# First local attention: the next batch's tokens split into halves by GpSimd and turned by DMA transposes

## The chip, the cores and the metric

One core of a Trainium2 chip runs the whole program. The metric is the device time of one execution in microseconds. The kernel before takes 3689.03 us in the median of three runs (3686.04 to 3690.8).

## What is computed

Two decoder layers on x of 4 x 1024 tokens and 512 features, each of an attention, a cross attention and a feed-forward part, every one with a layer norm in front and a residual behind. The change touches the first part alone, an attention in which each token looks at 33 neighbours:

```
x = x + _L0_attn_ref(_layernorm(x, axis=-1), L0_attn_w_qkv, L0_attn_b_qkv, L0_attn_w_out, L0_attn_b_out)
...
WINDOW = 33
PAD = WINDOW // 2
qkv = x @ w_qkv.T + b_qkv
qkv = qkv.reshape(b, s, NUM_HEADS, 3 * HEAD_DIM).transpose(0, 2, 1, 3)
q, k, v = jnp.split(qkv, 3, axis=-1)
...
scores = jnp.einsum('bhsd,bhswd->bhsw', q, k_win) / jnp.sqrt(jnp.asarray(HEAD_DIM, dtype=q.dtype))
attn = jax.nn.softmax(scores, axis=-1)
ctx = jnp.einsum('bhsw,bhswd->bhsd', attn, v_win)
ctx = ctx.transpose(0, 2, 1, 3).reshape(b, s, HIDDEN)
return ctx @ w_out.T + b_out
```

## The kernel before

Six stages follow one another, each with its own buffers and a barrier behind it: window attention (the part above), block attention, expert feed-forward, band attention, cross attention and an fp8 feed-forward. Every fp32 matrix is held as two fp16 halves, high and low, and a product is three matmuls (`TERMS`).

`window_attention` goes through four batches of 1024 tokens (8 tiles of 128). The code of each engine is written out by hand in its own block (`sp` is SyncE, whose queue issues the DMAs, `pool` GpSimd, `pe` TensorE, `act` ScalarE, `dve` VectorE), and semaphores join them. A batch b has three parts:

- The projections (`project`, 24 items): v, q and k from `n.xt`, the normalized tokens with features on the partitions, in two halves. ScalarE evicts each item into `full` (q and k) and takes the high half, VectorE subtracts the low one. The rows of v go to DRAM and come back by windows, which SyncE issues (`next_rows`, L926 and L930).
- The heads (`LocalHeads.tensor`, `scalar`, `vector`): 11 tiles of 96 queries, two steps (units of 8 heads) per tile. In a step TensorE makes the scores (mask matmul L674, L680), VectorE the maxima (L787), ScalarE eight exponentials (L766); TensorE turns the probabilities (L699), ScalarE (L779) and VectorE (L808) evict them as halves, TensorE weighs v (L728), VectorE normalizes (L795, L797). After every second step the output of a tile is turned and split in the same way (an "out" group).
- The out projection (`out_projection_tensor`, L552), the residual sum (L565), and with `stream_rows` on SyncE the stores, the turning of the next stage's tokens (`tokens_turn`, L267, a DMA transpose) and the loads of the next batch's residual rows.

Beside the heads of batch b the tokens of batch b+1 are prepared. GpSimd normalizes a tile of rows into `n.xn`, which has two slots (`norm_rows_gpsimd`, L357 and L358). In steps 4, 6, ..., 18 the heads have one more group, a "tokens" group: TensorE flips the tile's four 128x128 blocks into a PSUM bank (L703), ScalarE copies the bank to the high half of `n.xt` (L779), and VectorE subtracts to the low half (L808). The steps are given by `norm_steps`, and GpSimd waits for the flip of tile t before it writes tile t+2 (`wait_tokens_turned`). The last batch has no tokens groups (`ahead` is false there).

```
tokens = [("tokens", self.norm_steps.index(step), 0)] if ahead and step in self.norm_steps else []
...
elif kind == "tokens":
    pe.wait_ge(self.n.xn_ready, NT * (b + 1) + index + 1)
    for k in range(KC):
        last = pe.transpose(bank[:, k * P:(k + 1) * P], self.n.xn[:, index % 2, k * P:(k + 1) * P],
                            self.consts.ident[:, :])
```

Of the kernel before, what the change touches and what calls it, by code (L numbers as in the profile page):

```python
# [14 lines left out]
F16 = mybir.dt.float16  # L15
# [327 lines left out]
def norm_rows_gpsimd(pool, n, b, wait_turned=None, behind=None):  # L343

    for t in range(NT):
        if t == 0:
            pool.wait_ge(n.rstd_ready, b + 1)
        elif t >= 2:  # L350
            if wait_turned is None:
                pool.wait_ge(n.xn_transposed, NT * b + t - 1)
            else:
                wait_turned(t - 2)


        pool.tensor_tensor(n.pool_fence[:, t:t + 1], n.consts.eps[:, 0:1], n.consts.eps[:, 0:1], ALU.add)  # L357
        pool.tensor_scalar(n.xn[:, t % 2, :], n.x[:, t, :], n.mv[:, t, 0:1], n.rstd[:, t:t + 1],  # L358
                           ALU.subtract, ALU.mult).then_inc(n.xn_ready, 1)
        if behind is not None:  # L360
            behind(t)
# [477 lines left out]
def window_attention(nc, consts, psum, x_in, x_out, dram):  # L839
    stack, sb, sem = scoped(nc)  # L840
    with stack:
# [5 lines left out]
        def bias_loads(sp):  # L847
# [20 lines left out]
        mask_filled = sem("wa_mask_filled")  # L868
        projected, proj_hi, proj_lo = sem("wa_projected"), sem("wa_proj_hi"), sem("wa_proj_lo")
        local = LocalHeads(nc, sb, sem, "wa", n, NW, QW, 1, mask,  # L870
                           lambda p, r, g, tile: qt[p][r, g, tile * QW:tile * QW + P], kt, v, ot,
                           norm_steps=[2 * t + 4 for t in range(NT)])
        o = OutProjection(ot=ot, wo=wo, projected=sem("wa_out_projected"), bias=bo[:, :], biased=sem("wa_biased"))
        k = Tokens(sb, sem, "wa", n, dram["ba_tokens"], scale=DH ** -0.5, slots=3)
        full = sb("wa_full", [P, 2, 512], F32)
        bias_scaled, full_ready = sem("wa_bias_scaled"), sem("wa_full_ready")

        qscale = 1.0 / (WS * DH ** 0.5)
        QK_ITEMS = 2 * KC * 2
# [27 lines left out]
        with nc.Block() as block:  # L907
            @block.sync
            def _(sp):
                def next_rows(b, follows):  # L910
                    if follows:
                        sp.wait_ge(n.xn_ready, NT * (b + 1))
                        for t in range(NT):
                            sp.dma_start(n.x[:, t, :], tokens_in(x_in, b + 1, t)).then_inc(n.x_loaded[t], 16)
                    if b >= 1:
                        sp.wait_ge(v_loaded, 16 * NW * b)
                    else:
                        edges = v_all[:, :, 0, :, :].rearrange("p q h d -> p q (h d)")
                        sp.wait_ge(zeroed, 5)
                        for first, last in ((0, HALF_WIN), (HALF_WIN + S, PADDED)):  # L920
                            sp.dma_start(v_rows[first:last, :, :],
                                         edges[0:last - first, :, :]).then_inc(v_edges, 16)
                        sp.wait_ge(v_edges, 32)
                    for t in range(NT):
                        sp.wait_ge(proj_lo, ITEMS * b + 2 * t + 1)
                        sp.dma_start(v_rows[HALF_WIN + t * P:HALF_WIN + (t + 1) * P, :, :],  # L926
                                     v_stage[:, :, :, :].rearrange("p q h d -> p q (h d)")).then_inc(v_stored, 16)
                    sp.wait_ge(v_stored, 16 * NT * (b + 1))
                    for win in range(NW):
                        sp.dma_start(v_all[:, :, win, :, :].rearrange("p q h d -> p q (h d)"),  # L930
                                     v_rows[win * QW:win * QW + P, :, :]).then_inc(v_loaded, 16)

                for t in range(NT):
                    load_residual(sp, n, x_in, 0, t)
                stream_rows(sp, n, x_in, x_out, k, before=next_rows)

            @block.gpsimd
            def _(pool):
                for part in range(2):
                    for edge in (slice(0, HALF_WIN), slice(HALF_WIN + S, PADDED)):  # L940
                        pool.memset(n.xt[part][:, :, edge], 0.0).then_inc(pads_ready, 1)
                for part in range(2):
                    for edge in (slice(0, HALF_WIN), slice(HALF_WIN + S, PADDED)):
                        pool.memset(kt[part][:, :, edge], 0.0)
                    pool.memset(qt[part][:, :, S:SQ], 0.0)
                    pool.memset(local.pt[part][:, :, :, :, QW:P], 1.0)
                pool.memset(v_all[:, :, 0, :, 0:DH], 0.0).then_inc(zeroed, 1)
                pool.memset(v_all[:, 0, 0, :, DH:VC], 1.0).then_inc(zeroed, 1)
                pool.memset(v_all[:, 1, 0, :, DH:VC], 0.0).then_inc(zeroed, 1)
                pool.memset(v_stage[:, 0, :, DH:VC], 1.0).then_inc(zeroed, 1)  # L950
                pool.memset(v_stage[:, 1, :, DH:VC], 0.0).then_inc(zeroed, 1)
                pool.memset(mask[:, :], 0.0).then_inc(mask_filled, 1)
                pool.wait_ge(mask_filled, 1)

                by_head = mask[:, :].rearrange("p (g c) -> p g c", c=P)
                pool.affine_select(out=by_head, in_=by_head, compare_op=ALU.is_ge, fill=MASKED, base=0,
                                   pattern=[[0, 4], [1, P]], channel_multiplier=-1).then_inc(mask_filled, 1)
                pool.wait_ge(mask_filled, 2)
                pool.affine_select(out=by_head, in_=by_head, compare_op=ALU.is_ge, fill=MASKED,
                                   base=2 * HALF_WIN, pattern=[[0, 4], [-1, P]], channel_multiplier=1).then_inc(ready, 1)  # L960
                pool.wait_ge(rows_loaded, 32)
                pool.tensor_scalar(bqk[:, 0, :], bqk[:, 0, :], DH ** -0.5, 1.0, ALU.mult, ALU.mult).then_inc(bias_scaled, 1)
                for b in range(B):
                    out_bias_gpsimd(pool, n, o, b)
                    if b + 1 < B:
                        norm_gpsimd(pool, n, b + 1)
                        norm_rows_gpsimd(pool, n, b + 1, lambda t: local.wait_tokens_turned(pool, b, t))
                    tokens_gpsimd(pool, k, b)

            @block.tensor  # L970
            def _(pe):
                pe.wait_ge(pads_ready, 4)

                def project(b, i):
                    if i >= 8:
                        pe.wait_ge(proj_lo, ITEMS * b + i - 7)
                    elif i == 4:

                        pe.wait_ge(proj_lo, ITEMS * b + 1)
                    bank = psum[:, item_bank(i), :]  # L980
                    if v_tile(i) is None:
                        item_at = qk_item(i)
                        m, half = (item_at % (2 * KC)) // 2, item_at % 2
                        wt = wq if item_at < QK_ITEMS // 2 else wk
                        cols = slice(HALF_WIN + half * 512, HALF_WIN + half * 512 + 512)
                        for j, (c, (p, q)) in enumerate((c, term) for c in range(KC) for term in TERMS):
                            last = pe.matmul(bank, wt[p][:, c, m * P:(m + 1) * P], n.xt[q][:, c, cols],
                                             start=(j == 0), stop=(j == 3 * KC - 1))
                        last.then_inc(projected, 1)
                    else:  # L990
                        cols = slice(HALF_WIN + v_tile(i) * P, HALF_WIN + (v_tile(i) + 1) * P)
                        for c in range(KC):
                            for p, q in TERMS:
                                pe.matmul(bank, n.xt[p][:, c, cols], wv[q][:, c, :],
                                          start=(c == 0 and (p, q) == (0, 0)), stop=False)

                        pe.matmul(bank, consts.ones[:, 0:P], bv[:, :],
                                  start=False, stop=True).then_inc(projected, 1)

                def sequence(b, ahead):  # L1000
                    for i in range(ITEMS):
                        project(b, i)
                    pe.wait_ge(proj_lo, ITEMS * (b + 1))
                    pe.wait_ge(ready, 1)
                    pe.wait_ge(v_loaded, 16 * NW * (b + 1))
                    local.tensor(pe, b, ahead)
                    out_projection_tensor(pe, n, o, b)

                pe.wait_ge(n.xt_lo, NT)
                sequences(pe, sequence)  # L1010
# [1578 lines left out]
```

## Time and profile before

| what | value |
|---|---|
| median of three runs | 3689.03 us |
| the profiled execution | 3689.56 us |
| its span | 3687.8 us |
| TensorE matmul busy | 3077.8 us (83%) |
| VectorE busy | 2698.4 us (73%) |
| ScalarE busy | 2332.4 us (63%) |
| GpSimd busy | 1058.7 us (29%) |
| mean granted TensorE clock | 0.928 of full |

All times of the trace are microseconds from the start of the span. The shares are means over six stages with different limits, and the stage of this change, window attention, lies between 38 and 740 us. So the views of the trace are to be read in stretches of that stage. PE is the matmul side of TensorE, PEld its weight loads, DVE VectorE, ACT ScalarE, POOL GpSimd, SPq the queue of SyncE.

### The profile page before, as it was taken

The page shows a single profiled execution, that of the slowest core. Times are in us where ns is not written, and L with a number is a line of the kernel's source. Part 1 is how long each engine was busy: PE and PEld are TensorE (multiplying, and loading weights), DVE is VectorE, ACT ScalarE, POOL GpSimd, SP SyncE. Part 2 cuts the span into 40 slices and gives each one's busy share as a digit, 9 for nine tenths or more (in the row PEclk, how much of TensorE's full clock was granted, in tenths as well). Part 3 has the DMA queues.
Part 4 walks back from the last instruction along what each step waited for, and adds up shares of the span by engine and source line. Part 5 has one row for each costly group of instructions (what it writes and reads, how often), then busy time and mean ns, then how long its engine had stood idle before and what let it go on. Part 6 is the DMA issues. An engine that isn't in the chain of part 4 may idle for free. (4 is left out here: it accounts for less than half of the span.)

```text
span 3687.8 us, 77444 instructions
## 1 busy us (share of the span) xinstructions
PE 3077.8 (83%) x30696; PEld 1830.7 (50%) x30836; DVE 2698.4 (73%) x4017; ACT 2332.4 (63%) x4361; POOL 1058.7 (29%) x1854
## 2 busy tenths in 40 slices
PE   6999999878998755899688878998799879998823
PEld 3647474555665443444345544555455545555411
DVE  4848483777897665444379888888788888889788
ACT  3838374676786534333268877778777777788534
POOL 2232322156537235233122222222222222222122
PEclk9999999988998877999899999999999999999956
DMA  4050504266265375344399999999999999999843
GB/s 156 21 170 2 171 14 136 65 221 203 77 183 164 100 255 192 93 128 123 104 208 194 195 202 202 202 198 191 213 196 198 194 214 195 199 201 196 161 153 129
DMA packets 1346682, 591.77 MB, mean 160 GB/s; under 512 B 1181202, under 2 KB 1267858, under 8 KB 1343764
## 3 DMA queue, kind: packets, MB, share of 16 engines
q1 hardware_dynamic: 1342292, 570.03, 70.0%
q0 software_dynamic: 4032, 16.78, 1.2%
q8 instruction: 247, 4.05, 0.4%
q14 instruction: 111, 0.91, 0.1%
HBM read 183.63 MB, written 109.45 MB: 79 GB/s over the span
## 5 line engine op out<-in xcount | busy, mean ns | idle before, releaser
L2259 DVE SCALAR_TENSOR_TENSOR ca_halves<-ca_probs,ca_inv,ca_halves 128x1024 f16<-128x1024 f32 x512 | 655.1, 1279 | 138.8 <-ACT ca_halves L2187 132.0
L2187 ACT ACTIVATE ca_halves<-ca_probs,ca_inv 128x1024 f16<-128x1024 f32 x512 | 586.1, 1145 | 151.6 <-DMA ca_pt<-ca_halves 145.9
L2253 DVE TENSOR_REDUCE ca_neg_max<-banks 128x1 f32<-128x1024 f32 x512 | 623.1, 1217 | 65.2 <-PE banks L2056 63.5
L2179 ACT ACTIVATE ca_probs<-banks,ca_neg_max 128x1024 f32<-128x1024 f32 x512 | 567.7, 1109 | 82.0 <-DVE ca_neg_max L2253 79.3
L2056 PE MATMUL banks<-ca_kt,ca_qt 64*128 64x512 f16 x3072 | 388.7, 387 | 102.3 <-ACT ca_probs L2179 100.8
L2022 POOL TENSOR_SCALAR ca_inv<-ca_total 128x1 f32<-128x1 f32 x512 | 97.6, 191 | 1225.5 <-ACT ca_probs L2179 1225.5
L2076 PE MATMUL banks<-ca_pt,ca_v 128*64 128x256 f16 x6144 | 392.1, 278 | 18.4 <-DMA ca_pt<-ca_halves 18.4
L2076 PEld LDWEIGHTS banks<-ca_pt,ca_v 128*64 128x64 f16 x6144 | 322.3, 111 | 120.2 <-issue 104.6
L2025 POOL TENSOR_TENSOR ca_inv<-ca_inv,ca_minus_one 128x1 f32<-128x1 f32 x512 | 280.4, 548 | 42.6
L2056 PEld LDWEIGHTS banks<-ca_kt,ca_qt 64*128 64x128 f16 x3072 | 133.7, 95 | 297.5 <-issue 121.3
L2037 PE MATMUL banks<-ca_ct,ca_w 128*128 128x512 f16 x768 | 180.9, 386 | 53.0 <-DVE ca_kt L2233 29.5
L2045 PE MATMUL banks<-ca_w,ca_ct 128*128 128x128 f16 x3072 | 189.4, 223 | 30.1 <-issue 16.7
L2045 PEld LDWEIGHTS banks<-ca_w,ca_ct 128*128 128x128 f16 x3072 | 179.3, 100 | 53.7 <-issue 44.9
L766 ACT ACTIVATE wa_probs<-banks,wa_neg_max 128x128 f32<-128x128 f32 x704 | 191.7, 406 | 14.9 <-DVE wa_neg_max L787 14.9
L766 ACT ACTIVATE ba_probs<-banks,ba_neg_max 128x256 f32<-128x256 f32 (+1 forms) x512 | 196.1, 492 | 4.8 <-DVE ba_neg_max L787 4.0
L2097 PE MATMUL banks<-ca_wo,ca_ot 128*128 128x512 f16 x768 | 173.9, 381 | 12.6 <-issue 7.4
L2037 PE MATMUL banks<-ca_xt,ca_w 128*128 128x512 f16 x768 | 177.5, 381 | 2.9 <-DVE ca_qt L2233 2.7
L808 DVE TENSOR_TENSOR ba_pt<-banks,ba_pt 128x512 f16<-128x512 f32 x240 | 154.9, 683 | 28.1 <-ACT ba_pt L779 27.5
L787 DVE TENSOR_REDUCE ba_neg_max<-banks 128x4 f32<-128x1024 f32 (+1 forms) x128 | 146.8, 1148 | 37.8 <-PE banks L680 37.8
L779 ACT ACTIVATE ba_pt<-banks 128x512 f16<-128x512 f32 x240 | 134.9, 629 | 32.7 <-PE banks L699 31.0
L2037 PEld LDWEIGHTS banks<-ca_ct,ca_w 128*128 128x128 f16 x768 | 71.0, 99 | 154.1 <-DVE ca_kt L2233 44.7
L699 PE MATMUL banks<-ident,ba_probs 128*128 128x128 f32 x960 | 141.7, 290 | 6.7 <-ACT ba_probs L766 3.8
(303 smaller groups left out, 5635.7 us busy)
## 6 DMA issues: line engine op xcount, KB each, us to landing
ca_w<-ca_w_parts SPq DMA_DIRECT2D x32, 768.0 KB, 5.6
wa_v<-v_rows SPq DMA_DIRECT2D x44, 264.0 KB, 4.6
v_rows<-wa_v_stage SPq DMA_DIRECT2D x32, 264.0 KB, 2.2
wa_x<-in_x SPq DMA_DIRECT2D x32, 256.0 KB, 5.2
wa_ring<-in_x SPq DMA_DIRECT2D x32, 256.0 KB, 3.8
x_after_window_attention<-wa_ring SPq DMA_DIRECT2D x32, 256.0 KB, 3.3
ba_tokens<-wa_tok_turned SPq DMA_DIRECT2D x32, 256.0 KB, 3.7
ba_xt<-ba_tokens SPq DMA_DIRECT2D x32, 256.0 KB, 7.4
```

The costliest lines, as they stand in the source:

```text
L766: act.activation(self.probs[:, u % 2, j, g, k0:], self.psum[:, 2 * (u % 2) + j, g * width + k0:(g + 1) * width], ACT.Exp, bias=self.neg_ma ...
L808: dve.tensor_tensor(lo, self.bank(group, f), hi, ALU.subtract).then_inc(self.flip_lo, 1)
L2025: pool.tensor_tensor(inv[:, at], inv[:, at], minus_one[:, :], ALU.pow).then_inc(inverted, 1)
L2037: last = pe.matmul(psum[:, bank, :], w[:, turn % 2, m, p, k, :], source, start=(j == 0), stop=(j == 3 * KC - 1))
L2045: last = pe.matmul(psum[:, bank, cols], ct[p][:, k, t * P:(t + 1) * P], w[:, turn % 2, 2, q, k, :], start=(j == 0), stop=(j == 3 * KC - 1))
L2056: last = pe.matmul(psum[:, 2 * ((2 * step + h) % SLOTS) + half, :], qt[a][p][r, t * P:(t + 1) * P], kt[a][q][r, half * HALF:(half + 1) * H ...
L2076: last = pe.matmul(psum[r, OUT_BANK, 0:2 * P], v[turn % 2][q][:, kb, r], pt[:, first:first + 2, h, NT * p + kb, :], start=(kb == 0 and (p, ...
L2097: last = pe.matmul(psum[:, SPARE, :], ot[p][:, (PAIRS * b + pair) % OT_SLOTS, t * P:(t + 1) * P], wo[q][:, pair, :], start=((pair, p, q) = ...
L2179: act.activation(probs[:, slot, :], scores(i), ACT.Exp, bias=neg_max[:, slot:slot + 1], accum_out=total[:, slot:slot + 1]).then_inc(exped, 1)
L2187: act.activation(halves[:, slot, 0, :], probs[:, slot, :], ACT.Copy, scale=inv[:, slot:slot + 1]).then_inc(split_hi, 1)
L2253: dve.tensor_reduce(out=neg_max[:, slot:slot + 1], in_=scores(i), axis=X_AXIS, op=ALU.max, negate=True).then_inc(maxed, 1)
L2259: dve.scalar_tensor_tensor(out=halves[:, slot, 1, :], in0=probs[:, slot, :], scalar=inv[:, slot:slot + 1], in1=halves[:, slot, 0, :], op0= ...
```

## The change

The tokens groups are gone from the heads (no `norm_steps`). After each normalized tile GpSimd rounds it to fp16 (high half) and subtracts (low half), with the tokens still on the partitions. Both go to `full`, the buffer that ScalarE uses for q and k in the projections and that is free beside the heads; it is read as two slots of two halves. SyncE then issues two DMA transposes per tile, one for each half, from there to `n.xt`. They are queued behind the loads of v and ahead of the stores of the residual rows. TensorE waits for the last transposes of both slots before it projects the next batch. GpSimd waits for the end of the projections before the first two tiles (`full` is in use until then), and for the transposes of tile t-2 before it fills a slot again.

```diff
         local = LocalHeads(nc, sb, sem, "wa", n, NW, QW, 1, mask,
-                           lambda p, r, g, tile: qt[p][r, g, tile * QW:tile * QW + P], kt, v, ot,
-                           norm_steps=[2 * t + 4 for t in range(NT)])
+                           lambda p, r, g, tile: qt[p][r, g, tile * QW:tile * QW + P], kt, v, ot)
...
+        def next_halves(t):
+            return full[:, t % 2, :].bitcast(F16).rearrange("p (q c) -> p q c", q=2)
+        def next_done(b, t):
+            return 32 * (NT // 2 * b + t // 2 + 1)
...
+                    if follows:
+                        sp.wait_ge(projected, ITEMS * (b + 1))
+                        for t in range(NT):
+                            sp.wait_ge(next_high, NT * b + t + 1)
+                            sp.wait_ge(next_low, NT * b + t + 1)
+                            for p in range(2):
+                                sp.dma_start_transpose(n.xt[p][:, :, HALF_WIN + t * P:HALF_WIN + (t + 1) * P],
+                                                       next_halves(t)[:, p, :]).then_inc(next_turned[t % 2], 16)
...
+                def halves_of(b, t):
+                    if t >= 0:
+                        if t < 2:
+                            pool.wait_ge(proj_lo, ITEMS * (b + 1))
+                        else:
+                            pool.wait_ge(next_turned[t % 2], next_done(b, t - 2))
+                        pool.wait_ge(n.xn_ready, NT * (b + 1) + t + 1)
+                        pool.tensor_scalar(next_halves(t)[:, 0, :], n.xn[:, t % 2, :], 1.0, 1.0,
+                                           ALU.mult, ALU.mult).then_inc(next_high, 1)
+                        pool.wait_ge(next_high, NT * b + t + 1)
+                        pool.tensor_tensor(next_halves(t)[:, 1, :], n.xn[:, t % 2, :], next_halves(t)[:, 0, :],
+                                           ALU.subtract).then_inc(next_low, 1)
+                def rows_free(b, t):
+                    pool.wait_ge(next_low, NT * b + t + 1)
...
-                        norm_rows_gpsimd(pool, n, b + 1, lambda t: local.wait_tokens_turned(pool, b, t))
+                        norm_rows_gpsimd(pool, n, b + 1, lambda t: rows_free(b, t), lambda t: halves_of(b, t - 1))
+                        halves_of(b, NT - 1)
...
+                    if b >= 1:
+                        for slot in range(2):
+                            pe.wait_ge(next_turned[slot], next_done(b - 1, NT - 1))
```

ScalarE in the heads of the first batch, over two steps (one tile of queries), first before the change and then with it (`wa_probs` are the exponentials, `wa_pt` the turned probabilities, `wa_ot` the turned output, `wa_xt` the next tokens):

```order
L766 ACTIVATE wa_probs<-banks,wa_neg_max 128x128 x8
L779 ACTIVATE wa_pt<-banks 128x4x96 x2
L779 ACTIVATE wa_xt<-banks 128x4x128
L766 ACTIVATE wa_probs<-banks,wa_neg_max 128x128 x8
L779 ACTIVATE wa_pt<-banks 128x4x96 x2
L779 ACTIVATE wa_ot<-banks 128x4x96
```

```order
L766 ACTIVATE wa_probs<-banks,wa_neg_max 128x128 x8
L779 ACTIVATE wa_pt<-banks 128x4x96 x2
L766 ACTIVATE wa_probs<-banks,wa_neg_max 128x128 x8
L779 ACTIVATE wa_pt<-banks 128x4x96 x2
L779 ACTIVATE wa_ot<-banks 128x4x96
```

Each pair of steps loses the copy to `wa_xt`, eight per batch in three batches; TensorE loses four flips and VectorE one subtraction at the same places.

SyncE's queue in the first batch, between the projections and the first residual stores, as a piece of the difference (`v_rows` is v in DRAM, `wa_full` holds the halves):

```order
-L926 DMA v_rows<-wa_v_stage 128x2x528 x8
-L930 DMA wa_v<-v_rows 128x2x528 x11
+L935 DMA v_rows<-wa_v_stage 128x2x528 x8
+L939 DMA wa_v<-v_rows 128x2x528 x11
+L947 DMA_TRANSPOSE wa_xt<-wa_full 128x4x128 x16
 L421 DMA x_after_window_attention<-wa_ring 128x512 x2
 L267 DMA_TRANSPOSE wa_tok_turned<-wa_tok_halves 128x8x128
```

Sixteen transposes come between the loads of v and the first stores, in three of the four batches; no other row of this queue moves.

## Rows read from the trace of the kernel before

**Rows 1.** Stretches, heads of the four batches: window, length, busy us (instructions) per engine.
```profile
core 0: us, PE busy (x) PEld busy (x) DVE busy (x) ACT busy (x) POOL busy (x), PEclk, DMA share, GB/s
...
108.87:189.22 80.35, 72.81 (x1333) 60.02 (x1351) 70.92 (x139) 71.79 (x239) 19.80 (x18) 0.98 0.01 3
...
281.66:363.43 81.77, 75.12 (x1332) 61.50 (x1351) 70.94 (x139) 71.90 (x239) 19.80 (x18) 0.94 0.01 3
...
455.06:537.32 82.26, 75.61 (x1332) 61.77 (x1351) 70.82 (x139) 72.09 (x239) 19.80 (x18) 0.92 0.01 2
...
628.13:704.73 76.60, 68.98 (x1301) 56.60 (x1319) 65.05 (x121) 67.91 (x231) 0.00 (x0) 0.98 0.01 3
```

**Rows 2.** Stretches, steady part of the heads, first and last batch.
```profile
129.87:163.00 33.13, 32.61 (x611) 27.59 (x620) 32.25 (x61) 33.12 (x111) 11.22 (x11) 1.00 0.01 3
...
645.17:694.33 49.16, 48.24 (x952) 40.46 (x963) 46.55 (x88) 48.84 (x169) 0.00 (x0) 1.00 0.01 3
```

**Rows 3.** Timeline of TensorE, mask matmuls two steps apart: start, length, what.
```profile
143.10 0.38 PE L674 MATMUL banks<-wa_mask,ident_b 128*128 128x512 bf16 x1
...
149.72 0.38 PE L674 MATMUL banks<-wa_mask,ident_b 128*128 128x512 bf16 x1
...
645.86 0.38 PE L674 MATMUL banks<-wa_mask,ident_b 128*128 128x512 bf16 x1
...
652.01 0.38 PE L674 MATMUL banks<-wa_mask,ident_b 128*128 128x512 bf16 x1
```

**Rows 4.** Instructions of the token groups: ns min/median/max; one tile's flips from the timeline.
```profile
L779 ACT ACTIVATE wa_xt<-banks x24: 597/597/597, 129.8 to 523.8; 128x512 f16<-128x512 f32 x24
L808 DVE TENSOR_TENSOR wa_xt<-banks,wa_xt x24: 678/680/681, 131.0 to 525.0; 128x512 f16<-128x512 f32 x24
...
142.42 0.64 PE L703 MATMUL banks<-ident,wa_xn 128*128 128x128 f32 x4
```

**Rows 5.** Stretch at the beginning of the second batch's heads.
```profile
281.00:291.00 10.00, 7.77 (x84) 5.65 (x87) 5.29 (x15) 4.83 (x17) 6.34 (x6) 0.55 0.01 2
```

**Rows 6.** GpSimd: timeline of the first batch's normalization, and forms by tile.
```profile
111.97 0.19 POOL L357 TENSOR_TENSOR wa_pool_fence<-eps 128x1 f32<-128x1 f32 x1
...
163.17 2.07 POOL L358 TENSOR_SCALAR wa_xn<-wa_x,wa_mv,wa_rstd 128x512 f32<-128x512 f32 x1
195.49 0.19 POOL L210 TENSOR_TENSOR wa_tok_rstd<-wa_tok_mv,eps 128x1 f32<-128x1 f32 x1 [30.25 <-DVE wa_tok_mv L203]
...
L1185 POOL TENSOR_SCALAR ba_cw<-ba_cw x32: 608/617/630, 815.0 to 1195.7; 128x512 f16<-128x512 f32 x32
...
L1189 POOL TENSOR_TENSOR ba_cw<-ba_cw x32: 1152/1158/1171, 816.4 to 1197.1; 128x512 f16<-128x512 f32 x32
```

**Rows 7.** SyncE's queue in the first batch, and the transposes by tile.
```profile
86.64 6.43 SPq L930 DMA_DIRECT2D wa_v<-v_rows  x11
...
194.49 2.92 SPq L421 DMA_DIRECT2D x_after_window_attention<-wa_ring  x2
...
L267 SPq DMA_TRANSPOSE wa_tok_turned<-wa_tok_halves x32: 1243/1330/2079, 200.7 to 734.8; - x32
...
DMA to landing us min/median/max: 2.5/3.8/6.0
...
L1998 SPq DMA_TRANSPOSE ca_pt<-ca_halves x512: 1441/2299/5817, 1871.4 to 3485.2; - x171
```

**Rows 8.** Second batch's projections: waits behind the stores of v, timelines.
```profile
240.17 0.60 ACT L1030 ACTIVATE wa_v_stage<-banks 128x512 f16<-128x512 f32 x1 [20.59 <-DMA v_rows<-wa_v_stage]
...
241.56 2.76 PE L994 MATMUL banks<-wa_wv,wa_xt 128*128 128x512 f16 x12 [1.73 <-DVE wa_v_stage L1049]
```

**Rows 9.** Block attention: the stretch, and VectorE's subtraction by tile.
```profile
752.00:1240.00 488.00, 451.00 (x5903) 310.62 (x5962) 400.54 (x765) 367.13 (x860) 249.89 (x277) 0.92 0.49 158
...
L808 DVE TENSOR_TENSOR ba_pt<-banks,ba_pt x240: 677/680/693, 758.7 to 1244.0; 128x512 f16<-128x512 f32 x120
```

More of the change, by code:

```diff
@@ L876, in window_attention @@
         bias_scaled, full_ready = sem("wa_bias_scaled"), sem("wa_full_ready")
+        next_high, next_low = sem("wa_next_high"), sem("wa_next_low")
+        next_turned = [sem(f"wa_next_turned{i}") for i in range(2)]
+        def next_halves(t):
+            return full[:, t % 2, :].bitcast(F16).rearrange("p (q c) -> p q c", q=2)
+        def next_done(b, t):
+            return 32 * (NT // 2 * b + t // 2 + 1)
         qscale = 1.0 / (WS * DH ** 0.5)
```

## Prediction

> **What bounds the kernel now.** I read four views in this order. First the busy time in stretches: the stage "window attention" does four batches, one after the other, and each has a part with the attention heads (scores, exponentials, turns, weighing). It takes 80.35, 81.77 and 82.26 us in the first three batches and 76.60 us in the last [rows 1]. The last batch differs from the others in just what this change is about: no batch follows it, so no next tokens are normalized, turned and split beside its heads.
>
> Second, the same view inside the heads, where the pace is steady. In the first batch ScalarE is busy for 33.12 of 33.13 us, VectorE for 32.25, TensorE for 32.61. In the last batch ScalarE has 48.84 of 49.16 us, VectorE 46.55, TensorE 48.24 [rows 2]. TensorE's busy time is modelled and overlaps, so I don't call it full. ScalarE is the engine with no idle time in either: it sets the pace.
>
> Third, the timeline of TensorE, where each step of the heads opens with the mask's matmul. Two steps (one tile of queries) take 149.72 - 143.10 = 6.62 us with a token tile in them, and 652.01 - 645.86 = 6.15 us without one [rows 3]. So a token tile costs 0.47 us of pace, although ScalarE's copy of it takes 0.597, VectorE's subtraction 0.680, and TensorE's four flips some 0.64 [rows 4]; the rest is taken up by overlap between instructions on the engines.
>
> Fourth, the queues that shall take the work over, GpSimd and SyncE: they are below.
>
> **The change, part by part.** The times are set against the profiled execution, 3689.56 us with a span of 3687.8; the median of the three runs is 3689.03, so 0.5 lower.
>
> Removed: in three batches, 8 token groups each: four TensorE flips, one ScalarE copy, one VectorE subtraction. The three engines lose them together, and the last batch shows the heads without them. The saving by steps is 8 x 0.47 = 3.8 us a batch; by whole stretches of the undisturbed first and last batch it is 80.35 - 76.60 = 3.75 [rows 1]. I take 3.75. The second and third batches are 1.4 and 1.9 us longer than the first; their first ten us run at a lower granted clock (0.55 in the second batch, that is, mostly at the 1.2 GHz level [rows 5]), before the first token step, and I leave that as it is. The sum is 3 x 3.75 = 11.25 us. Ends: all of ScalarE's copy would be 8 x 0.597 x 3 = 14.3 us; nothing at all would be 0.
>
> Added on GpSimd: per tile a rounding to fp16 and a subtraction. This trace has both forms elsewhere, 0.617 and 1.158 us [rows 6]. With the fence of 0.19 and the normalization of 2.07 [rows 6] a tile takes 4.04, with the gaps after each wait some 4.2; eight make 34 us. GpSimd begins at 112 us in the first batch and then needs nothing of TensorE, so it is through at about 146 to 150, where it now ends at 165.2 [rows 6], since it is now paced by the flips. Its next work (the rstd of the out projection's tokens) is first wanted at 195.5. Cost: nothing, covered by 45 us of slack.
>
> Added on SyncE and the DMA engines: 16 transposes of 128x512 a batch, queued behind the loads of v (last one issued at 93 us) and ahead of the first store of the residual at 194.49 [rows 7]. A transpose of twice that size holds the queue for 1.33 us and lands 3.8 us after issue [rows 7]. By that, two per tile hold the queue for at most 2.7 us, less than GpSimd's 4.2 for a tile, so SyncE follows GpSimd and is done near 155. The two slots of the buffer are used again 6.4 us after they were filled (one tile of GpSimd's work and the normalization of the next); issue and landing of the pair take 1.33 + 1.33 + 3.8 = 6.5, so a few tenths of a stall per tile may show on GpSimd, which has the time. Lower bound: nothing. Upper bound: the transposes of cross attention, which compete with a full DMA queue, hold their queue for 2.3 us in the median and 5.8 at most [rows 7]; here the DMA engines are 0.01 busy in the heads [rows 1], so I take the short one. Even 16 x 2.3 = 37 us ends at 155.
>
> Here a page speaks against the change. The Trainium skill, "VectorE: DVE Perf Modes", sections on the three transpose paths and the rules for authors, gives 390 ns for a 128x128 turn by TensorE against 1309 ns by the DMA crossbar, and says to use TensorE where a PSUM destination is acceptable. By its figure the 64 blocks of a batch would take an estimated 84 us of transfers; by this trace, where eight blocks land in 3.8 us, a third of that or less. I go by the trace.
>
> Added waits: TensorE waits for the last two tiles' transposes before it projects the next batch, at 211.6 us in the first batch, some 55 us after they land. GpSimd's wait for the end of the projections is over before it starts. SyncE's wait for the projections (108.9) holds up nothing, since its next entry is the store at 194. Cost: nothing, with the cover named.
>
> What is late next? After the heads everything hangs on their end: the out projection, the stores, the loads of the next x, the stores of v. In the second batch ScalarE waits 20.59 us for a store of v, and TensorE stands for 1.73 us behind it [rows 8]. This chain starts with the residual rows, which come 3.75 us earlier too, so it slides whole. Later stages start from a barrier and don't see the change.
>
> Sum: 3689.56 - 11.25 = 3678.3; against the median 3677.8. I say **3678**, 0.30% less.
>
> **The rivals.**
>
> Contention between GpSimd and VectorE (no change). GpSimd now reads SBUF for 34 us on end beside a VectorE that has few per cent to spare. If VectorE's instructions grew by a tenth in that time, 3.4 us a batch would go, and with it the gain: about 3688. Against it: in block attention GpSimd does these two forms for 249.89 of 488 us, and the same VectorE subtraction there runs between 677 and 693 ns with a median of 680 [rows 9], as in [rows 4]. I give it, together with the case that the transposes hold up something of the heads that I don't see here, 0.07.
>
> A lower clock (part of the gain). TensorE's steps would get pauses of some 0.2 us. In the last batch they have them, and the steady stretch still has a granted clock of 1.00 [rows 2]. But the slow ten us at the beginning [rows 5] may grow or come in all batches: at the level of the second and third batch 1.4 to 1.9 us each, so a gain of 5.5 to 9 and a time of 3680 to 3684. Chance 0.09. As many may go the other way, which is 3674 to 3676 and lies in the main case.
>
> SyncE's queue becomes the bound (slower). The 16 transposes lie ahead of the residual's stores. The first can start at 118 us (behind two normalizations, a rounding and a subtraction). They decide from (194.5 - 118) / 16 = 4.8 us each. At the 5.8 us that cross attention shows at worst they end at 118 + 93 = 211, 16 us late; and since TensorE already stands behind the stores of v [rows 8], each us of that costs one: 3 x 16 - 11 = 37 us more, about 3726. For it: nothing in this kernel has this form with a strided destination (rows of xt that lie 1088 elements apart). Against it: idle DMA engines [rows 1]. Chance 0.07, of which 0.02 for a mild form within 0.2%. By the Trainium skill's figure ("VectorE: DVE Perf Modes", the three transpose paths) the estimated 84 us would end at 202, 7.5 us late, and give 3689 + 22 - 11 = 3700.
>
> The change doesn't do what it says: the order of instructions shows that the three engines lose their rows, so I give this none of its own.
>
> **How the numbers follow.** Main case 0.77: 3673 to 3682, likeliest 3678. Part of the gain 0.09, none 0.07, slower 0.07. A measurement of this kernel tells about 0.2% from no change, 7.4 us: faster means below 3681.7, slower above 3696.4. Faster: 0.77 and a third of the partial case, 0.80. Within: the rest of the partial case, the case without a gain and the mild end of SyncE's, 0.15. Slower: 0.05. The range of 8 in 10 runs from 3672, below the main case by the spread of the runs, to 3686, which takes in the partial case.
>
> **What would show it.** In the changed profile: the heads of batches one to three at 76.6, 78.0 and 78.5 us; two steps in 6.15 us; GpSimd's 24 roundings near 0.62 and 24 subtractions near 1.16, ending before 155 us in the first batch; 48 transposes that hold the queue for 1.4 us or less and are issued before 160; a DMA share of some tenths between 115 and 155 us; VectorE's subtraction still 548 ns for 128x384; no wait of TensorE for a transpose. It would be wrong if the two-step pace stayed above 6.4 us, if the first store of the residual in a batch came later after the heads than the present 5.3 us (189.22 to 194.49), or if the heads shrank and the following 92 us of projections grew.

## The result and the profile after

The changed kernel takes 3674.69 us in the median of 20 runs, against 3687.93 us in 20 runs of the kernel before. The ratio is 0.9963, with a 95% interval of 0.9952 to 0.9975: 13.6 us less, between 9.2 and 17.7. (One of the 20 executions lasted 8945.9 us; the comparison leaves it out, and nothing here explains it.) The profiled execution took 3674.19 us. The first lines of its page:

```profile
span 3672.5 us, 77467 instructions
...
PE 3071.8 (84%) x30740; PEld 1816.5 (49%) x30740; DVE 2683.9 (73%) x3993; ACT 2322.0 (63%) x4337; POOL 1100.8 (30%) x1902
```

GpSimd has 42 us more than before and ScalarE and VectorE have 10 and 15 less. TensorE's 6 are not to be compared: the trace before has 30696 records of matmuls beside 30836 of weight loads, this one 30740 of each. What that does to the readings comes below. The heads of the four batches, by stretches, as in [rows 1]:

```profile
108.94:185.76 76.82, 70.48 (x1321) 56.71 (x1321) 66.26 (x131) 67.91 (x231) 33.84 (x34) 0.98 0.14 30
277.21:355.91 78.70, 73.41 (x1320) 58.20 (x1321) 66.32 (x131) 68.20 (x231) 33.81 (x34) 0.92 0.14 29
449.09:530.20 81.11, 75.83 (x1320) 59.85 (x1321) 66.47 (x131) 68.43 (x231) 33.83 (x34) 0.90 0.18 28
620.51:697.28 76.77, 70.44 (x1320) 56.44 (x1320) 65.26 (x121) 67.91 (x231) 0.00 (x0) 0.98 0.01 3
```

The first batch is as long as the last one now, 3.53 us shorter than before. The second and third won 3.07 and 1.15 us in this execution: ScalarE's and VectorE's work is the same in all (67.9 to 68.4 and 66.3 to 66.5 us), and what differs is the granted clock, 0.92 and 0.90 against 0.98. So the whole stage, from the first heads' beginning to the last heads' end, is 588.34 us against 595.86, a gain of 7.5 and not 11.25. The spans differ by 15.3. The rest came in block attention, whose instructions are the same: the weight loads of its mask matmuls reach from 743.6 to 1216.8 us, 473.2, where they reached over 484.2 before, at a mean clock of 0.93 against 0.90 in the stretch 735 to 1220. Some 5 us of it were lost again by the end of cross attention, whose first transpose of probabilities comes 20.4 us earlier than before and whose last one 15.6. Nothing in those stages was changed, so I count these two as differences between two executions, and go by the ratio over 20. That the stage itself gained is seen in other traces too: two kernels with cuts that will turn out to free nothing in the pace (the small copy and the small subtraction, below) take 598.75 and 595.79 us for it, and two with all token groups gone (nothing in their place; GpSimd's subtraction four times) take 588.16 and 585.23.

Now the work that took the flips' place. GpSimd's two new forms and SyncE's queue in the first batch, and the transposes by tile (ns min/median/max, then the time from issue to landing in us):

```profile
L988 POOL TENSOR_SCALAR wa_full<-wa_xn x24: 615/617/626, 116.8 to 485.2; 128x512 f16<-128x512 f32 x24
L991 POOL TENSOR_TENSOR wa_full<-wa_xn,wa_full x24: 1153/1158/1164, 117.5 to 485.9; 128x512 f16<-128x512 f32 x24
...
144.48 1.15 POOL L991 TENSOR_TENSOR wa_full<-wa_xn,wa_full 128x512 f16<-128x512 f32 x1
...
118.78 31.07 SPq L947 DMA_TRANSPOSE wa_xt<-wa_full  x16
191.03 2.92 SPq L421 DMA_DIRECT2D x_after_window_attention<-wa_ring  x2
...
L947 SPq DMA_TRANSPOSE wa_xt<-wa_full x48: 1189/1267/2418, 118.8 to 488.4; - x48
...
DMA to landing us min/median/max: 2.3/2.4/4.3
```

GpSimd's last subtraction ends at 145.6 and the last transpose is issued by 149.9, 41 us before the queue's next entry, the first store. That store comes 5.27 us after the heads, as before. Both covers held.

### The profile page after: what moved, and what is told of

Read it like the earlier page. It is cut to its first block and busy times, and to the rows that moved or that the text cites. A ratio compares the mean times of both kernels' runs of the same rounds, so it can differ in the third digit from the quotient of the medians.

```text
span 3672.5 us, 77467 instructions
## 1 busy us (share of the span) xinstructions
PE 3071.8 (84%) x30740; PEld 1816.5 (49%) x30740; DVE 2683.9 (73%) x3993; ACT 2322.0 (63%) x4337; POOL 1100.8 (30%) x1902
## 5 line engine op out<-in xcount | busy, mean ns | idle before, releaser
L2114 PE MATMUL banks<-ca_pt,ca_v 128*64 128x256 f16 x6144 | 389.9, 277 | 15.3 <-DMA ca_pt<-ca_halves 15.2
```

The source lines that it names most:

```text
L2114: last = pe.matmul(psum[r, OUT_BANK, 0:2 * P], v[turn % 2][q][:, kb, r], pt[:, first:first + 2, h, NT * p + kb, :], start=(kb == 0 and (p, ...
```

## The experiments

Two questions were open. Is the replacement free, and what sets the pace of the heads? I had said ScalarE, but three engines lost work at once, so the result can't tell.

**Nothing in the place of the groups.** Edit, against the kernel before:

```diff
-                           norm_steps=[2 * t + 4 for t in range(NT)])
...
-                        norm_rows_gpsimd(pool, n, b + 1, lambda t: local.wait_tokens_turned(pool, b, t))
+                        norm_rows_gpsimd(pool, n, b + 1, lambda t: pool.wait_ge(n.xn_ready, NT * (b + 1) + t + 1))
```

> The kernel before without the token groups and with nothing in their place: the next batches' tokens are still normalized by GpSimd, but not turned, so batches two to four project the first batch's tokens. It is the most that the change could win. My theory (the replacement on GpSimd and SyncE is hidden whole): heads of the first three batches like the changed kernel's, two steps in 6.15 us, the first batch's heads 76.6 to 76.9 us (76.82 with the change, 80.35 before), and a time within 0.15% of the changed kernel, 3672 to 3679 us. Rival (the replacement costs part of the gain): the first batch's heads 76.8 or less but the time more than 4 us below the changed kernel's 3674.7, that is under 3670.

It took 3675.69 us in the median of 11 runs, a ratio to before of 0.9965 (0.9951 to 0.9979). The changed kernel's ratio is 0.9963 (0.9952 to 0.9975): a cost of GpSimd's and SyncE's new work is not seen, and by an estimate from the two intervals some 6 us are the most that they could hide. Two steps take 6.14 us (494.80 to 500.94), as expected. The heads' length was missed: in its profile the first batch took 79.56 us and the last 76.58:

```profile
108.04:187.60 79.56, 72.28 (x1300) 58.90 (x1318) 66.24 (x131) 68.32 (x231) 19.61 (x18) 0.91 0.01 3
...
619.62:696.20 76.58, 68.97 (x1300) 56.59 (x1318) 65.09 (x121) 67.91 (x231) 0.00 (x0) 0.98 0.01 3
```

Again the clock, 0.91 against 0.98 (over 109 to 119 us it was 0.53, where the kernel before and the changed one have 0.83). From here on I read the pace in stretches at full clock, from one mask matmul to the one two steps later, and not the length of the heads.

**One engine at a time.** Three kernels, each the kernel before with the token group's work cut on one engine only. ScalarE copies 8 of 128 columns:

```diff
+                few = 8 if group[0] == "tokens" else self.rows
-                act.activation(self.destination(group)[0], self.bank(group, f), ACT.Copy).then_inc(self.flip_hi, 1)
+                act.activation(self.destination(group)[0][:, :, 0:few], self.bank(group, f)[:, :, 0:few],
+                               ACT.Copy).then_inc(self.flip_hi, 1)
```

> The kernel before, but ScalarE copies 8 of 128 columns per block in a token group (the rest of the high half keeps older values). If ScalarE sets the pace of the heads, this alone takes nearly all of the 0.47 us per token tile: two steps in 6.15 to 6.3 us instead of 6.62, the first batch's heads 77 to 78 us. If TensorE or VectorE set the pace, two steps stay at 6.5 or more.

TensorE flips one block of four:

```diff
-            for k in range(KC):
+            for k in range(1):
                 last = pe.transpose(bank[:, k * P:(k + 1) * P], self.n.xn[:, index % 2, k * P:(k + 1) * P],
```

> The kernel before, but TensorE flips one of the four blocks in a token group (the other three are whatever the bank held). If ScalarE sets the pace, two steps stay at 6.55 to 6.62 us and the first batch's heads at 80 us. If TensorE sets it, two steps fall by about 0.45 to 6.15 and the heads to 76.8 us.

VectorE subtracts 8 of 128 columns (the same edit as ScalarE's, on the subtraction):

> The kernel before, but VectorE subtracts 8 of 128 columns per block in a token group (the rest of the low half keeps older values). If ScalarE sets the pace, two steps stay at 6.55 to 6.62 us and the first batch's heads at 80 us. If VectorE sets it, two steps fall towards 6.1 us and the heads below 77.5 us.

TensorE's timeline at full clock, third batch, mask matmuls two steps apart; first the kernel with the small copy:

```profile
494.56 0.38 PE L674 MATMUL banks<-wa_mask,ident_b 128*128 128x512 bf16 x1
...
501.18 0.38 PE L674 MATMUL banks<-wa_mask,ident_b 128*128 128x512 bf16 x1
```

the one with one flip:

```profile
495.89 0.38 PE L674 MATMUL banks<-wa_mask,ident_b 128*128 128x512 bf16 x1 [0.28 <-ACT wa_probs L766]
...
502.42 0.38 PE L674 MATMUL banks<-wa_mask,ident_b 128*128 128x512 bf16 x1 [0.28 <-ACT wa_probs L766]
```

and the one with the small subtraction:

```profile
491.86 0.38 PE L674 MATMUL banks<-wa_mask,ident_b 128*128 128x512 bf16 x1
...
498.48 0.38 PE L674 MATMUL banks<-wa_mask,ident_b 128*128 128x512 bf16 x1
```

6.62, 6.53 and 6.62 us. (These traces, like the one before, lack the record of the first of the two mask matmuls, hence x1; the starts of the second compare like with like.) My theory had 6.15 to 6.3 for the copy and is wrong: ScalarE's copy can go for nothing. The one flip hit neither of its two forecasts, 6.55 to 6.62 or 6.15. Taking flips away gives 0.09 us and then something new, a TensorE that waits for ScalarE's exponentials in each pair of steps, where there was no such wait before. The 0.28 us in the row is partly the missing record; the weight loads, which are all there, wait too:

```profile
502.19 0.11 PEld L674 LDWEIGHTS banks<-wa_mask,ident_b 128*128 128x128 bf16 x2 [0.24 <-ACT wa_probs L766]
```

So I read that TensorE sets the pace, and that ScalarE stands right behind it, at 6.53. VectorE has room. The single times (3679.2, 3684.0 and 3681.6 us) lie within what one execution of the kernel before can take, 3672 to 3697, and say nothing.

**Both.** If these two are the limits, both edits together must give what neither gives:

> The kernel before with both edits of the earlier runs: TensorE flips one of the four blocks and ScalarE copies 8 of 128 columns in a token group (most of the next tokens are wrong or old values). Alone they took 0.00 (copy) and 0.08 us (flips) of the 6.62 us of two steps. If TensorE sets the pace at 6.62 and ScalarE stands right behind at 6.54, both together take 6.15 + one flip's 0.12 = 6.27 us. If a third thing, VectorE or a wait between the engines, sets it, two steps stay over 6.4.

```profile
496.01 0.59 PE L674 MATMUL banks<-wa_mask,ident_b 128*128 128x512 bf16 x2
...
502.31 0.59 PE L674 MATMUL banks<-wa_mask,ident_b 128*128 128x512 bf16 x2
```

6.30 us, with no wait of TensorE in the rows: 6.15 and one flip, within 0.03 of what was expected. The gain is 0.32, where the parts alone gave 0.00 and 0.09.

**The copy put back.** From the other side, the changed kernel with eight copies of the same size on ScalarE:

```diff
+                    def again(step):
+                        if ahead and step in range(4, 20, 2):
+                            act.activation(k.halves[:, 0, 0, :], bo[:, :], ACT.Copy)
-                    local.scalar(act, b, ahead)
+                    local.scalar(act, b, ahead, again)
```

> The changed kernel with a copy of 128x512 put back on ScalarE at the eight steps where the token copy was (it copies the bias rows into an idle buffer, so TensorE and VectorE have nothing of it). The time of such a copy from SBUF is 0.63 us against 0.60 from PSUM. If ScalarE stands 0.08 us behind TensorE before the change, two steps go from 6.15 back to 6.54 to 6.6 us in batches one to three and the first batch's heads to about 80 us: a change that had moved the flips alone would have won next to nothing. If ScalarE has slack of its own, two steps stay at 6.15.

The changed kernel at full clock, third batch:

```profile
495.70 0.59 PE L674 MATMUL banks<-wa_mask,ident_b 128*128 128x512 bf16 x2
...
501.84 0.59 PE L674 MATMUL banks<-wa_mask,ident_b 128*128 128x512 bf16 x2
```

and with the copies:

```profile
497.28 0.60 PE L674 MATMUL banks<-wa_mask,ident_b 128*128 128x512 bf16 x2 [0.20 <-ACT wa_probs L766]
...
503.82 0.60 PE L674 MATMUL banks<-wa_mask,ident_b 128*128 128x512 bf16 x2 [0.19 <-ACT wa_probs L766]
```

6.14 against 6.54 us, and the first batch's heads take 80.44 (3690.1 us in one execution). By this pace a change that had moved the flips and left ScalarE its copy would have won 0.08 us of the 0.48 per pair of steps. (This copy reads SBUF and takes 0.63 us where the old one read PSUM and took 0.60, and it waits for no flip; a kernel that really splits on ScalarE and turns by DMA was not run.)

Two traces also show what ScalarE looks like where it does hold TensorE up. Its exponentials over 480 to 520 us, in the kernel before, with one flip, and with the copy put back:

```profile
L766 ACT ACTIVATE wa_probs<-banks,wa_neg_max x97: 361/394/424, 479.7 to 519.5; 128x128 f32<-128x128 f32 x97
```

```profile
L766 ACT ACTIVATE wa_probs<-banks,wa_neg_max x100: 556/800/915, 480.2 to 519.9; 128x128 f32<-128x128 f32 x100
```

```profile
L766 ACT ACTIVATE wa_probs<-banks,wa_neg_max x100: 481/818/920, 479.7 to 519.3; 128x128 f32<-128x128 f32 x100
```

Eight of them still take 2.00 us from the first one's start to the start of what follows, in all three. So the records overlap and are longer where ScalarE is behind, and its busy time is near 100% in all three kernels. Here the busy share doesn't tell the cases apart, and the length of the records does.

**How much room the queue has.** The changed kernel with each transpose issued two or four times; the extra ones write a buffer that is idle beside the heads, and a tile's transposes must have landed before the next tile's start.

```diff
+                            if t >= 1:
+                                sp.wait_ge(next_turned[(t - 1) % 2], next_done(b, t - 1))
                             for p in range(2):
                                 sp.dma_start_transpose(n.xt[p][:, :, HALF_WIN + t * P:HALF_WIN + (t + 1) * P],
                                                        next_halves(t)[:, p, :]).then_inc(next_turned[t % 2], 16)
+                                for i in range(p * (REPEAT - 1), (p + 1) * (REPEAT - 1)):
+                                    sp.dma_start_transpose(k.turned[:, i // 2, i % 2 * KC:(i % 2 + 1) * KC, :],
+                                                           next_halves(t)[:, p, :]).then_inc(next_turned[t % 2], 16)
```

> The changed kernel with every transpose of next tokens issued twice (the second one writes a buffer that is idle beside the heads), and each tile's transposes landed before the next tile's start. 32 x 1.27 + 8 x 2.4 = 60 us of queue, from 119 to about 179 us in the first batch, before the first residual store at 191. My theory (the queue has slack): heads of the first batch 76.8 us, first store still at 191, projections 90 to 93 us, time as the changed kernel's, 3663 to 3687. Rival (transposes disturb the heads, through contention): two steps over 6.15 us where transposes run.

Its last transpose is issued at 178, as expected, and two steps take 136.05 to 142.20 us, 6.15, in the midst of them. But the one time, 3691.28 us, is above the range, and the heads are long in all batches, the last one too, which has no transposes beside it:

```profile
109.04:188.99 79.95, 74.06 (x1320) 59.00 (x1321) 66.47 (x131) 68.44 (x231) 34.05 (x34) 0.91 0.33 55
...
624.41:704.38 79.97, 74.05 (x1320) 58.99 (x1320) 65.27 (x121) 68.44 (x231) 0.00 (x0) 0.91 0.01 3
```

The slow clock began before the first transpose, which is issued at 118.9 us, and it is the same in the last batch:

```profile
109.00:119.00 10.00, 8.20 (x88) 5.11 (x88) 5.61 (x15) 5.42 (x20) 8.26 (x9) 0.61 0.01 2
...
624.40:634.40 10.00, 8.19 (x88) 5.08 (x88) 4.42 (x5) 5.45 (x20) 0.00 (x0) 0.61 0.01 2
```

So in those two batches no transpose beside the heads can have started it. A transpose beside the heads does not slow them at full clock. Whether so many of them make a low clock likelier elsewhere, this single run can't tell.

> The same with every transpose issued four times: 64 x 1.27 + 8 x 2.4 = 101 us of queue, from 119 to about 220 us, 29 us after the first residual store is due. By the prediction's rival the lateness passes on one to one: the stores of v come some 25 us later, the three following projection parts grow from 90-93 to 115-122 us, time about 3755 (3735 to 3770). The heads stay at 76.8 us. If the rest of the queue has slack of its own, the projections grow by much less than 25 us.

3757.63 us. SyncE's queue and TensorE at the end of the first batch's heads:

```profile
220.78 3.89 SPq L957 DMA_TRANSPOSE wa_tok_turned<-wa_full  x3
225.79 0.83 SPq L421 DMA_DIRECT2D x_after_window_attention<-wa_ring  x2
...
225.91 4.08 PE L1040 MATMUL banks<-wa_wv,wa_xt 128*128 128x512 f16 x12 [11.92 <-DMA wa_tok_turned<-wa_full]
```

The first store comes at 225.8, 34 us late, TensorE waits 11.92 us for the last transposes, and the three following projection parts take 120.7, 116.6 and 110.2 us instead of 91.5, 93.2 and 90.3: 29, 23 and 20 more. The time is in the expected range, the third part's growth below it. This was the prediction's rival on the slower side, and its mechanism is real, but not one to one: against 5.27 us behind the heads the first store is 34, 29 and 29 us late in the three batches, so 0.7 to 0.9 us is lost for each us of lateness. With two transposes per tile the queue ends 41 us before the point from which it decides.

**GpSimd beside VectorE.** The changed kernel with the subtraction done four times over:

```diff
+                        for i in range(3):
+                            pool.tensor_tensor(next_halves(t)[:, 1, :], n.xn[:, t % 2, :], next_halves(t)[:, 0, :],
+                                               ALU.subtract).then_inc(extra, 1)
+                            pool.wait_ge(extra, 3 * (NT * b + t) + i + 1)
```

> The changed kernel with GpSimd's subtraction done four times per tile, so that GpSimd works some 8 us per tile with two SBUF inputs most of the time, until about 176 us in the first batch. My theory (no contention with VectorE, whose instructions in the heads read PSUM and at most one SBUF tensor): VectorE's subtraction of 128x384 stays at 548 ns and its maximum at 1215, heads of the first batch 76.8 us. Rival (contention): those medians grow by 3% or more and two steps take over 6.2 us.

```profile
120.00:175.00 55.00, 55.00 (x1090) 45.22 (x1087) 52.01 (x99) 54.55 (x189) 52.22 (x49) 1.00 0.21 37
...
L808 DVE TENSOR_TENSOR wa_pt<-banks,wa_pt x176: 545/550/559, 117.0 to 688.8; 128x384 f16<-128x384 f32 x176
...
L787 DVE TENSOR_REDUCE wa_neg_max<-banks x88: 1211/1214/1225, 110.3 to 682.2; 128x8 f32<-128x1024 f32 x88
```

GpSimd is busy for 52.2 of 55 us, VectorE's medians are 550 and 1214 ns (548 and 1215 in the changed kernel), the first batch's heads take 76.78 us, and one execution 3674.3. No contention between these instructions. The Trainium skill, "SBUF — State Buffer", the section on who interferes with whom, says that a VectorE instruction with at most one SBUF input, outside the two-port modes, doesn't contend with GpSimd; by that rule, the trace agrees.

**The same for the outputs.** If four flips cost 0.47 us, the "out" groups, 11 in each of four batches, are worth more than the token groups. This kernel moves them too: GpSimd rounds and subtracts a tile of 96 queries, SyncE turns it into `ot`, and the out projection waits tile by tile (VectorE, too, waits for the split before it uses an output slot again):

```diff
+                    rows = local.out[0:QW, tile % 2, :, :, :, :].rearrange("p k a j d -> p (k a j d)")
+                    pool.wait_ge(local.normed, local.units * b + local.per_tile * (tile + 1))
+                    pool.tensor_scalar(out_halves(tile)[0:QW, 0, :], rows, 1.0, 1.0, ALU.mult, ALU.mult).then_inc(out_high, 1)
+                    pool.wait_ge(out_high, NW * b + tile + 1)
+                    pool.tensor_tensor(out_halves(tile)[0:QW, 1, :], rows, out_halves(tile)[0:QW, 0, :],
+                                       ALU.subtract).then_inc(out_low, 1)
...
+                            for p in range(2):
+                                sp.dma_start_transpose(ot[p][:, :, t * QW:(t + 1) * QW],
+                                                       out_halves(t)[0:QW, p, :]).then_inc(out_turned[t % 2], 16)
...
+                        pe.wait_ge(out_turned[tile % 2], out_done(b, tile))
+                        for last in [min(NW - 1, (t * P + P - 1) // QW)] for tile in (last - 1, last)])
```

> The changed kernel with the heads' outputs split and turned in the same way (GpSimd rounds and subtracts a tile of 96 queries, SyncE turns it), and the out projection waiting tile by tile. The token experiments say that TensorE sets the pace and four fp32 flips cost it 0.47 us, with ScalarE less than 0.1 behind while token copies are there. So without the out groups: two steps 5.68 us instead of 6.15, 11 x 0.47 = 5.2 us a batch, and some 3 us at the end of the heads, where the last out group's flip and split no longer stand before the out projection. 4 x 8 = 32 us less than the changed kernel, about 3643 us (3632 to 3655). Rival (GpSimd, at 4.15 + 1.9 us for two steps' tokens and outputs, or SyncE's queue becomes the bound): two steps of 6.0 us or more in batches one to three, 5.68 only in the last, and time 3655 to 3670.

3642.07 us in the median of 4 runs, a ratio to the kernel before of 0.9878 (0.9862 to 0.9895). TensorE's timeline in the second batch, steady part and end:

```profile
325.22 0.59 PE L677 MATMUL banks<-wa_mask,ident_b 128*128 128x512 bf16 x2
...
330.89 0.59 PE L677 MATMUL banks<-wa_mask,ident_b 128*128 128x512 bf16 x2
...
339.63 0.85 PE L731 MATMUL banks<-wa_v,wa_pt 128*128 128x33 f16 x24 [0.85 <-DVE wa_heads_out L805]
340.31 22.03 PE L554 MATMUL banks<-wa_wo,wa_ot 128*128 128x512 f16 x96
```

Two steps take 5.67 us, as worked out (5.68). The out projection begins 0.7 us after the last weighing matmuls, where it began 3.4 us after them (182.34 to 185.76 in the changed kernel's first batch). GpSimd is not the bound: in a steady stretch it is busy for 23.00 of 30 us. So both pieces, the pace and the end of the heads, have about the size that was expected. The heads as wholes can't confirm it: in the profiled execution they take 72.29, 69.16, 73.40 and 72.26 us at granted clocks of 0.91, 0.97, 0.88 and 0.89. The median is 32.6 us under the changed kernel's, 32 forecast, but the two were not run side by side.

## Why the prediction was right, and where it was not

The time: 3678 forecast, 3674.7 measured, inside 3672 to 3686. The gain, 11.25 us forecast, lies in the measured 9.2 to 17.7. How near 3678 came to 3674.7 is in part luck: the 20 executions spread over 24 us, and in the one that was profiled the stage gained only 7.5.

- **The term of the sum, 3.75 us a batch.** Right at equal clock: 80.35 to 76.82 in the first batch, and two steps of 6.14 us where 6.15 was forecast. In the second and third batch the forecasts of 78.0 and 78.5 us missed (78.70 and 81.11), since I took the slow stretch at their beginning as fixed and it is not.
- **What sets the pace.** This step failed: "ScalarE is the engine with no idle time in either: it sets the pace." The runs put TensorE there, with ScalarE 0.09 us behind. The number came out right because it was taken from a stretch without the groups, and not from the engine that I named. ScalarE's busy time was no proof: in [rows 2] it is 33.12 of 33.13 us in the first batch, where its copy could go for nothing, and in the last batch it had 0.32 us of idle time in those very rows. What misled me further was TensorE's busy time, 32.61 of 33.13 us, and the 0.2 us that seemed open ahead of the mask matmul in the last batch. Records were missing. The mask's matmuls by tile, before and then after:

```profile
L674 PEld LDWEIGHTS banks<-wa_mask,ident_b x176: 95/98/151, 108.6 to 691.5; 128*128 128x128 bf16 x176
L674 PE MATMUL banks<-wa_mask,ident_b x96: 377/379/634, 108.9 to 691.7; 128*128 128x512 bf16 x96
```

```profile
L674 PE MATMUL banks<-wa_mask,ident_b x176: 376/379/634, 108.9 to 684.3; 128*128 128x512 bf16 x176
```

The trace before has 96 of 176 matmuls beside 176 weight loads; the one after has them all, and TensorE is busy for 34.00 of 34 us from 129 to 163. In the steady heads TensorE was full all along, and the "pauses of some 0.2 us" that the rival of the lower clock rested on did not exist. With all records there, the flips show their price: in the changed kernel the four flips of an out group start 0.47 us ahead of the mask matmul behind them (501.37 and 501.84), the 0.47 us that a token group's four cost in pace. In the trace before the same distance reads 0.68 (149.04 to 149.72), since the matmul that filled the last 0.21 is not in it. "The rest is taken up by overlap" is thus wrong as an account: the 0.47 us are TensorE's flips whole, and nothing of ScalarE's 0.597.
- **GpSimd hidden.** Right: the forms took 617 and 1158 ns, it ended at 145.6 us (146 to 150 forecast), and of the few tenths of a stall per tile its timeline shows one, of 0.17 us, at the last tile.
- **SyncE hidden.** Right, with room: 1.27 us per transpose and 2.4 us to landing in the median. One sign failed: the longest held the queue for 2.42 us and not 1.4 or less, without harm. I had taken 1.33 and 3.8, the values of one twice as large. Between these two sizes the time on the queue hardly differs, the landing does. The page of the Trainium skill that the prediction set against the change ("VectorE: DVE Perf Modes", the three transpose paths) prices one 128x128 turn alone. Here a transpose of four such blocks lands in 2.4 us, and the turn was worth moving because TensorE was full and the DMA engines were idle.
- **The chain behind the heads slides whole.** Right: first store 5.27 us after the heads, projections 91.45, 93.18 and 90.31 us against 92.44, 91.63 and 90.81, the sum of the three the same within 0.1. The second alone grew, by 1.55; what moved it was not looked for.
- **The rivals.** Contention is refuted by a run. The argument against it in the prediction was weaker than it reads: 249.89 us is all of GpSimd's work in that stretch of block attention, and the two forms of [rows 6] are 57 of it. The queue's rival is refuted by its room of 41 us, and its price of one us per us was too high. The lower clock is real, but it strikes some batch of every kernel here, the one before included; that the change makes it likelier is neither shown nor excluded.

## What to carry to other kernels

Where several engines lose work together, a removal says what it is worth but not where; cut one engine at a time, then two, before building on the name of the bound. A busy share of 100% on one engine and 98% on another does not rank them: count the matmul records against the weight loads first, and look whether the records of the other engine are longer than their spacing. When two engines stand within a tenth of a microsecond, only a change that relieves both wins more than that tenth, and a DMA transpose with the split on GpSimd relieves three.

## What the runs showed of the hardware

The granted clock at the beginning of the heads differs from batch to batch and from execution to execution, and the difference can be more than this change wins per batch. In the changed kernel's profile the third batch begins with 0.50 for ten us and 0.64 for ten more:

```profile
449.00:459.00 10.00, 8.74 (x86) 5.58 (x87) 4.95 (x14) 4.78 (x17) 8.20 (x9) 0.50 0.01 2
459.00:469.00 10.00, 10.00 (x144) 7.47 (x142) 6.58 (x12) 7.67 (x27) 9.68 (x10) 0.64 0.29 66
```

0.50 is the 1.2 GHz level throughout, 0.64 a mix of it with 2.4 GHz. Ahead of it TensorE had been busy with projections at full clock and then waited 2.17 us for their last split. But it waits just so ahead of the heads of all four batches, two of which begin with 0.83, so the wait alone does not decide, and the cause stays open. In this trace the same instructions took 76.8 to 81.1 us. Over 19 of the 20 runs the changed kernel spread from 3663 to 3687 us, so that a single time could have shown anything from no change to twice the gain.

Four fp32 flips of 128x128 cost TensorE's pace 0.47 us, 0.12 each, though each record shows 0.27: records of flips in a row overlap.
